# Four-batch language-model tower: the causal mask of the second attention written as zeros by GpSimd instead of added to the scores by TensorE

**Trace summary.** The page is one execution under the profiler, slowest core; times in us unless marked ns, Lnnn a source line. Parts: engine busy times, 40 slices in busy tenths (PEclk is TensorE's granted clock), DMA queues, the critical chain, the costliest instruction groups (busy, mean ns, idle before and its releaser), DMA issues.

```text
span 610.6 us, 8748 instructions
## 1 busy us (share of the span) xinstructions
PE 542.2 (89%) x3356; PEld 224.2 (37%) x3356; DVE 367.8 (60%) x682; ACT 272.5 (45%) x343; POOL 197.3 (32%) x130
## 2 busy tenths in 40 slices
PE   0197889999979899999999989999999999799687
PEld 0122234434444333344334432335443334335332
DVE  3425658987645878666677854453676857572431
ACT  0053453345746432586334363666444235425133
POOL 6478420020130321113211970011836105707310
PEclk9998997999976999989999999999999999989879
DMA  8411041300130350003100130000005000000002
GB/s 172 108 26 22 1 79 20 59 3 1 25 57 2 98 121 3 2 1 106 35 1 2 48 94 2 0 1 2 2 3 137 1 1 2 1 2 0 18 1 53
DMA packets 16290, 20.03 MB, mean 33 GB/s; under 512 B 8973, under 2 KB 10029, under 8 KB 16113
## 3 DMA queue, kind: packets, MB, share of 16 engines
q1 hardware_dynamic: 15224, 18.42, 13.0%
q0 software_dynamic: 1024, 1.05, 0.9%
HBM read 13.48 MB, written 1.26 MB: 24 GB/s over the span
## 4 chain that ended last, share of the span: by engine, by line
PE 66%; DVE 11%; POOL 7%; ACT 5%; issue 4%; SPq 4%; DMA 2%; POOLq 0%; ACTq 0%; DVEq 0%
PE sums_ps L889 16%; PE slot L860 11%; PE slot L1043 6%; PE sums_ps L912 6%; POOL hs L439 5%; PE slot L971 5%; PE slot L993 4%; SPq L368 4%; PE slot L1078 3%; DVE mx L692 2%; PE slot L1093 2%; PE slot L867 2%; PE slot L875 2%; PE slot L1094 2%; PE slot L935 2%
## 5 line engine op out<-in xcount | busy, mean ns | idle before, releaser
L692 DVE TENSOR_REDUCE mx<-slot 128x2 f32<-128x1024 f32 (+3 forms) x80 | 87.2, 1116 | 32.9 <-PE slot L898 17.5
L432 POOL TENSOR_TENSOR rstd<-veps,minus_half 128x8 f32<-128x8 f32 (+1 forms) x20 | 41.5, 2077 | 196.0 <-DVE veps L664 85.0
L860 PE MATMUL slot<-tp,w_s 64*128 64x512 f32 (+1 forms) x320 | 91.2, 653 | 1.8 <-DVE ql L771 1.2
L542 ACT ACTIVATE work<-slot 128x1024 f32<-128x1024 f32 (+1 forms) x80 | 72.3, 938 | 35.7 <-PE slot L898 22.8
L757 DVE TENSOR_TENSOR work<-work,slot 128x1024 f32<-128x1024 f32 x48 | 58.6, 1221 | 47.4 <-ACT work L560 46.5
L560 ACT ACTIVATE work<-slot 128x1024 f32<-128x1024 f32 x48 | 48.9, 1024 | 81.5 <-PE slot L860 81.4
L889 PE MATMUL sums_ps<-work,w 128*64 128x512 f32 x256 | 72.1, 654 | 0.0
L462 POOL TENSOR_TENSOR gx<-gx,tp 128x512 f32<-128x512 f32 x32 | 42.5, 1352 | 86.7 <-DMA gx<-gate_rows 86.5
L473 POOL TENSOR_TENSOR sums<-sums,work 128x1024 f32<-128x1024 f32 x24 | 58.3, 2428 | 5.5 <-ACT work L581 4.0
L1043 PE MATMUL slot<-gx,w_s 64*128 64x512 f32 (+1 forms) x256 | 51.1, 609 | 4.6 <-DVE ka L777 1.8
L971 PE MATMUL slot<-ks,qs 48*128 48x512 f32 (+3 forms) x192 | 42.8, 470 | 8.3 <-DMA ks<-rope_a 6.4
(11 more groups left out here) (140 smaller groups left out, 710.2 us busy)
## 6 DMA issues: line engine op xcount, KB each, us to landing
gx<-gate_rows SPq DMA_DIRECT2D x64, 128.0 KB, 3.0
w_s<-in_wcat SPq DMA_DIRECT2D x2, 1042.0 KB, 10.5
qs<-rope_b SPq DMA_DIRECT2D x32, 64.0 KB, 2.4
ks<-rope_b SPq DMA_DIRECT2D x16, 64.0 KB, 2.5
qs<-rope_a SPq DMA_DIRECT2D x16, 64.0 KB, 2.4
out<-hs SPq DMA_DIRECT2D x8, 128.0 KB, 2.3
hs<-in_table,idx POOLq DMA_INDIRECT x32, 2.5
ks<-rope_a SPq DMA_DIRECT2D x8, 64.0 KB, 2.3
```

Source lines behind the costliest of these rows:

```text
L542: act.activation(dst[:, :, 0:n], slot[:, :, 0:n], ACT.Exp, scale=0.25).then_inc(emptied_by(b, name), 1)
L692: dve.tensor_reduce(mx[:, b % 2, :, heads[0]:heads[0] + n, blk, c], slot[:, :, 0:n * w].rearrange("p g (s w) -> p g s w", s=n), AX.X, ALU. ...
L860: ins = pe.matmul(slot[0:w.shape[1], c, :], w, src[D * c:D * c + D, :], start=True, stop=stop, skip_group_check=True, tile_position=(D * c ...
```

**Old kernel.**

| what | value |
|---|---|
| time, median of 3 runs | 609.11 us (608.23 to 609.84) |
| the profiled execution, its own time | 612.52 us |
| its span in the trace | 610.6 us |
| TensorE busy | 542.2 us (89%) |
| VectorE busy | 367.8 us (60%) |
| ScalarE busy | 272.5 us (45%) |
| GpSimd busy | 197.3 us (32%), 130 instructions |
| share of the chain that ended last | PE 66%, DVE 11%, POOL 7%, ACT 5% |

**Reference program.**

```python
scores = jnp.einsum('bhtd,bhsd->bhts', q, k) / jnp.sqrt(jnp.float32(HD))      # HD = 16, NH = 4, NKV = 2
causal = jnp.tril(jnp.ones((Tx, Tx), dtype=bool))
scores = jnp.where(causal[None, None], scores, jnp.float32(-1e+30))
att = jax.nn.softmax(scores, axis=-1)
y = jnp.einsum('bhts,bhsd->bhtd', att, v).transpose(0, 2, 1, 3).reshape(Bx, Tx, Cx)
x = x + y @ wo.T
```

**Patch.** On the diagonal blocks of the p2 steps TensorE no longer adds a mask. ScalarE takes the exponent of the unmasked scores, and GpSimd then writes zeros past the diagonal into the piece with `affine_select`, over 128 of the piece's queries for each head in it (256 or 512 elements a partition). It does so in the p2 step itself, in its place in the list, so after every GpSimd operation of the steps ahead. TensorE's `weigh2` waits for it through the new semaphore `p2_masked`. The m2 steps keep their mask, and the two constants of the other mask are no longer loaded. The order of the steps is the same.

```diff
--- before.py
+++ after.py
@@ -71,6 +71,9 @@
 WEIGHED_AT = {g[-1]: (TOGETHER[k - 1] if k else None) for k, g in enumerate(TOGETHER)}
 WEIGHED_IN = {u: (TOGETHER[k + 1][-1] if k + 1 < len(TOGETHER) else None)
               for k, g in enumerate(TOGETHER) for u in g}
+
+DIAGONAL = [range(TH * c, TH * c + TH) for c in range(C)]
+MASKED = [u for u, (j, c, _, _) in enumerate(PROB2) if j in DIAGONAL[c]]
 LAG = 2
 
 
@@ -176,9 +179,8 @@
             return ctx.enter_context(nc.psum_tensor(name, shape, dt))
 
         ident = sb("ident", [P, P])
-        mask = {}
-        for key in ("q", "k"):
-            mask[key] = (sb("mask_rows_" + key, [P, 2, P], BF16), sb("mask_cols_" + key, [P, D], BF16))
+        mask_rows = sb("mask_rows", [P, 2, P], BF16)
+        mask_cols = sb("mask_cols", [P, D], BF16)
         cos = sb("cos", [96, L])
         sin = sb("sin", [96, L])
         rank = sb("rank", [P, E1])
@@ -258,7 +260,7 @@
 
         names = """started ident_loaded idx_loaded w_loaded w_ready const_loaded w2_loaded memset_pool memset_dve
             filled step_v var1 rstd1 x1_ready var2 rstd2 x2_ready x2_scaled rope_ready qkh_ready qkl_ready mxt_ready
-            var3 rrms3 x3n_ready res_ready ex_ready gw_ready gx_ready var4 rstd4 x4_ready qh_ready ka_ready
+            p2_masked var3 rrms3 x3n_ready res_ready ex_ready gw_ready gx_ready var4 rstd4 x4_ready qh_ready ka_ready
             sum3 var5 rstd5 x5_ready others_ready otherst_ready stored""".split()
         signal = {n: ctx.enter_context(nc.semaphore(n)) for n in names}
 
@@ -273,7 +275,7 @@
                                     "negm3_placed"))
         gx_loaded = several("gx_loaded", NGX)
         NSPREAD = 18
-        NCONST = 17
+        NCONST = 15
 
         def wait_apart(eng, sem, count):
             eng.wait_ge(signal["started"], 1)
@@ -353,8 +355,7 @@
             sp.dma_start(lnw[:], a["lnw"]).then_inc(signal["w_loaded"], 16)
             for half in range(2):
                 sp.dma_start(w_s[D * half:D * half + D, :], a["wcat"]).then_inc(signal["w_loaded"], 16)
-            consts = [(mask["q"][0], a["mask_rows_q"]), (mask["q"][1], a["mask_cols_q"]),
-                      (mask["k"][0], a["mask_rows_k"]), (mask["k"][1], a["mask_cols_k"]),
+            consts = [(mask_rows, a["mask_rows_q"]), (mask_cols, a["mask_cols_q"]),
                       (cos, a["cos"]), (sin, a["sin"]), (wo, a["wo"]), (rank, a["rank"]), (block16, a["block16"]),
                       (w2_2, a["w2_2"]), (b1_2, a["b1_2"]), (b2_2, a["b2_2"]), (bq, a["bq"]), (bk, a["bk"]), (w2, a["w2"])]
             for dst, src in consts:
@@ -452,6 +453,15 @@
                 if stem == "x2":
                     pool.wait_ge(signal["x2_ready"], b + 1)
                     pool.tensor_tensor(x2[:, b], x2[:, b], dup(rstd[:, b, 0, :]), ALU.mult).then_inc(signal["x2_scaled"], 1)
+                if stem == "p2" and PROB2[k][0] in DIAGONAL[PROB2[k][1]]:
+
+                    j, c, w, heads = PROB2[k]
+                    n = len(heads)
+                    wait_emptied(pool, b, name)
+                    block = piece(b, name).rearrange("p (g n) -> p g n", g=NKV)[:, :, 0:n * w] \
+                        .rearrange("p g (s w) -> p g s w", s=n)[:, :, :, 0:P]
+                    pool.affine_select(block, block, pattern=[[0, NKV], [0, n], [1, P]], compare_op=ALU.is_ge, fill=0.0,
+                                       base=0, channel_multiplier=-1).then_inc(signal["p2_masked"], 1)
                 if stem == "wo":
                     power(b, signal["var3"], 1, signal["rrms3"])
                     pool.tensor_tensor(hs[:, b], hs[:, b], x2[:, b], ALU.add).then_inc(signal["res_ready"], 1)
@@ -891,17 +901,18 @@
                                     tile_position=(0, D * c))
                 ins.then_inc(weighed_by(b, step), 1)
 
-            def masked(dst, g, key):
-
-                m_rows, m_cols = mask[key]
+            def masked(dst, g):
+
                 for n in range(2):
-                    ins = pe.matmul(dst[:, D * n:D * n + D], m_rows[D * g:D * g + D, n, :], m_cols[D * g:D * g + D, :],
+                    ins = pe.matmul(dst[:, D * n:D * n + D], mask_rows[D * g:D * g + D, n, :], mask_cols[D * g:D * g + D, :],
                                     start=False, stop=True, skip_group_check=True, tile_position=(D * g, 0))
                 return ins
 
             def weigh2(b, tasks):
                 for u in tasks:
                     wait_emptied(pe, b, "p2.%d" % u)
+                    if u in MASKED:
+                        pe.wait_ge(signal["p2_masked"], len(MASKED) * b + MASKED.index(u) + 1)
                 for u in tasks:
                     j, c, w, heads = PROB2[u]
                     stage = "p2.%d" % c
@@ -973,7 +984,7 @@
                                             start=True, stop=not diagonal, skip_group_check=True, tile_position=(D * g, 0))
                         if diagonal:
                             for g in range(NKV):
-                                ins = masked(slot[:, g, n * w + w - P:n * w + w], g, "q")
+                                ins = masked(slot[:, g, n * w + w - P:n * w + w], g)
                     done(ins)
                 if stem == "negm":
                     slot = empty(b, name)
@@ -986,16 +997,12 @@
                         pe.wait_ge(negm_placed[b], 32)
                         wait_emptied(pe, b, "v")
                     q0 = HALF * (c + 1) - w
-                    diagonal = q0 == P * j
                     for n, s in enumerate(heads):
                         for g in range(NKV):
                             dst = slot[:, g, n * w:n * w + w]
                             ins = pe.matmul(dst, ks[D * g:D * g + 49, b % 2, P * j:P * j + P],
                                             qs[D * g:D * g + 49, b % 2, s, q0:q0 + w],
-                                            start=True, stop=not diagonal, skip_group_check=True, tile_position=(D * g, 0))
-                        if diagonal:
-                            for g in range(NKV):
-                                ins = masked(slot[:, g, n * w:n * w + P], g, "k")
+                                            start=True, stop=True, skip_group_check=True, tile_position=(D * g, 0))
                     done(ins)
                     if WEIGHED_AT.get(k):
                         if j == 1 and WEIGHED_AT[k] == TOGETHER[0]:
```

**Predicted.** The prediction took TensorE to bound the kernel (89% busy, 66% of the chain of waits). It summed 609.1 - 5 for masks + 10 for waits = 614 us, with 606.5 to 620 in 8 cases of 10.

**After the run.** The kernel now needs 5.2% more time.

| | before | after |
|---|---|---|
| median | 608.67 us (607.62 to 609.84, 4 runs) | 642.95 us (638.03 to 645.25, 4 runs) |
| ratio | | 1.0523, interval 1.0473 to 1.0573 |
| the profiled execution, its own time | 612.52 us | 644.51 us |
| its span | 610.6 us | 642.8 us |
| mean granted clock of TensorE, share of full speed | 0.955 | 0.911 |

What follows compares the result with a forecast made beforehand.

Steps and rivals of the forecast that it cites:

- the removed masks bring 4.5 to 5.8 us: TensorE, 64 quartets of mask matmuls in four batches: removing them saves 0.07 to 0.09 us each, nearly all on the path.
- a select costs 0.4 to 0.8 us: GpSimd, between exponent and weighing: each added select is small, estimated from the 1.3 us gate product of 512 columns.
- three places make TensorE wait 4.3, 2.8 and 3.4 us: Weighings of batch 1's step 18 and batch 2's steps 3 and 19 wait for selects behind earlier GpSimd operations.
- the 0.6 us more for the step behind the first of them: Batch 1's step 19: its select stands behind two more gate products, adding 0.6 us of waiting.
- similar orders in batches 0 and 3: Other selects behind earlier GpSimd operations in batches 0 and 3: may cost 1 to 2 us together.
- the three foreseen places: Batch 1's step 18, batch 2's steps 3 and 19: selects held by GpSimd's order, 4.3, 2.8 and 3.4 us of waiting.
- 2 to 3 us of the waits are absorbed later: TensorE's later waits for VectorE and ScalarE absorb about 2 to 3 of 12 to 13 us, leaving 10.
- The strongest way to the other side: VectorE, ScalarE or a DMA would hold TensorE anyway; 2 us of waits stay, about 606 us; chance of faster 0.19.

**Why the prediction had the direction and missed the size.**

The main cause of the loss is GpSimd's order. The selects that TensorE now needs for its next weighing stood behind reciprocal roots and gate products of other batches, which waited for VectorE or for a load. With nothing changed but that these operations come after the selects in GpSimd's own order, the kernel took 608.8 us in place of 643.0; the kernel before takes 610.0 beside it (ratio 0.9972, 0.9943 to 1.0001).

- **That the removed masks bring 4.5 to 5.8 us, nearly all on the path: right.** With the masks taken out and nothing in their place the time was 0.9918 of before, 5.0 us less (interval 3.2 to 6.8).
- **That a select costs 0.4 to 0.8 us and GpSimd has room: right.** The trace shows 0.42 us for 256 elements a partition and 0.64 for 512, and GpSimd is busy for 34% of the span.
- **That three places make TensorE wait 4.3, 2.8 and 3.4 us: right.** The trace after shows 4.06, 2.88 and 3.46. Only the 0.6 us more for the step behind the first of them does not show: its weighing, at 222.68 us, has no idle time ahead of it. A wait can be read ahead of the change from two rows: when the operation ahead in the queue ends, and when the consumer ran.
- **That similar orders in batches 0 and 3 cost 1 to 2 us together: wrong.** They were estimated and not read. Three such places waited for 12 us: 6.6 us behind the root of batch 3's c1T, ahead of the selects of batch 0's steps 18 and 19; 3.2 us behind the root and sum of batch 0's wo, ahead of batch 1's step 3; 2.3 us behind the root of batch 0's c3T, ahead of batch 3's step 3. The rows of the kernel before had them all, TensorE's weighing first and then the last GpSimd operation ahead of the select:

```profile
163.50 0.64 PE L912 MATMUL sums_ps<-work,v 128*32 128x256 f32 x8
165.57 3.74 POOL L432 TENSOR_TENSOR rstd<-veps,minus_half 128x16 f32<-128x16 f32 x1 [32.94 <-DVE veps L664]
...
172.23 0.85 PE L912 MATMUL sums_ps<-work,v 128*32 128x384 f32 x8
174.77 1.26 POOL L457 TENSOR_TENSOR hs<-hs,x 128x512 f32<-128x512 f32 x1
...
400.06 0.85 PE L912 MATMUL sums_ps<-work,v 128*32 128x384 f32 x8
398.42 1.65 POOL L432 TENSOR_TENSOR rstd<-veps,minus_half 128x8 f32<-128x8 f32 x1 [31.30 <-DVE veps L625]
```

  With 0.6 us for the first select and 1.0 for the pairs of selects at the other two, these rows give 6.4, 4.8 and 1.0 us, 12 together. The three places cost 14 to 15 us: so much remained when only the three foreseen places were undone (622.8 us, against 608.8 with all). With the first of them alone undone the kernel took 633.6 us, 9.3 less than the 643.0 of the changed kernel.
- **That 2 to 3 us of the waits are absorbed later, which leaves 10: the largest miss.** Something was absorbed: the wait of 3.8 us for the load of batch 2's keys, at 178 us before the change, is gone after it. But what a wait costs behind itself was put at nothing in the sum, without a reason, and it is more. The three foreseen places have 10.4 us of waits and cost 19 to 20 us, as undoing them alone took the time from 643.0 to 622.8. Behind a wait TensorE's granted clock was at its lower level: 0.50 to 0.66 over five stretches of 82 us in all, and 0.911 in the mean for 0.955 before. Part of this was there before the change: behind the 3.8 us for the keys the clock was 0.61 over 22 us. By the mean clocks about 59 us more are spent at the lower level. How much of the time is the clock's was tried by filling the waits with 44 useless matmuls, 19 us of work and no longer than the waits. TensorE then waited as long for the selects, but stood idle for only 8.7 us of it. The clock rose to 0.959 and the time fell to 624.7 us, by 18 us, or 20 by the ratios, with 15 to 25 left open by the intervals. So half of the loss or somewhat more is the slow stretches behind the waits, and the rest is the waits.

The Trainium skill, in TensorE: Matmul & The Clock Gate, section "What's actually happening", says that the array's clock is passed at half rate when the engine has been idle and at full rate when it has been busy. This case's trace agrees: two levels, and the lower one behind the waits of 2.3 to 6.6 us. The same page of the Trainium skill, section "Architectural detail: the array is 16× 32×32, not 1× 128×128", calls the queue of each of GpSimd's cores strictly first in, first out. The trace agrees: the select at 218.50 us starts as the gate product ahead of it ends (217.29 and 1.26 us), although ScalarE had written its piece by 214.3 us:

```profile
213.31 1.03 ACT L552 ACTIVATE work<-slot 128x1024 f32<-128x1024 f32 x1 [1.32 <-PE slot L1003]
```

The strongest way to the other side was that VectorE, ScalarE or a load would have held TensorE anyway, with 606 us. There was one such place, the 3.8 us before 178.0 us in the kernel before, ahead of all three foreseen places, of which the first is at 205.7 us. After the change two waits of 6.6 and 3.2 us and the slow clock lay ahead of it, and the matmuls that had waited for the load began at 187.3 us.

The sum of the parts: 5.0 us off for the masks, 25.0 on for the waits, 3.8 off for the wait that they took the place of and 18 to 20 on for the clock make 34 to 36 us; 34 were measured, 32 by the ratio. This is no test of the clock's share, which is itself a measured difference.

**What to carry to other kernels.**

Before a step of a tightly scheduled chain is handed to a mostly idle engine, list every operation that stands ahead of it in that engine's order, and for each read when it ends and when the consumer ran; all of them, not the likeliest three. Where TensorE is the bound, charge a wait of a few microseconds at more than its length, as the clock may be halved behind it: here the three foreseen places cost 1.9 times their waits and the three others 1.2 times. Then move the hand-off ahead of the operations that wait: this took back all of the 34 us here. What was left of the gain is 0.3%, with an interval that touches none: a well ordered hand-off (3 to 4 us for 48 selects) used up most of the 5 us of masks that it had replaced.

**What the runs showed of the hardware that was not expected.**

- A wait of TensorE as short as 2.3 us (the weighing at 428.44) was followed by a stretch in which the granted clock was at its lower level (0.59 in the mean from 428.4 to 441 us, in which TensorE was busy for 12.56 of 12.6 us). Behind the wait of 6.6 us, with another of 3.2 us inside the stretch, it was 0.52 for 37.6 us.
- The clock also fell once with no wait ahead: in the kernel before it was 0.50 from 396 to 398 us, though TensorE had been busy without a gap since 390. What it ran ahead of this were sixteen matmuls of one column:

```profile
392.63 1.84 PE L1109 MATMUL slot<-ones,sums 128*128 128x1 f32 x16
394.41 1.42 PE L889 MATMUL sums_ps<-work,w 128*64 128x512 f32 x4
```

- Matmuls without a purpose, put where the engine would have stood idle, made the whole program 18 us faster (643.0 to 624.7 us). Twice as many lost 14 of them again (639.2 us).
- One matmul of float32 operands of 64 x 512 leaves two records in the trace, so 13 pairs show as x52 in 11.37 us, 0.87 us a pair. The score matmuls, whose operands the kernel declares as float32r, carry the same label f32 and leave one record each: 192 in the four batches show as x192.
